# Normalising thirteen pairs while self attention ends, and first similarities ahead of the last projection

### Which function is being tuned?

```python
x = _layernorm(x + _L0_attn_ref(x, Wq, Wk, Wv, Wo, bo, proj))   # self attention by random features
x = _layernorm(x + _L0_xattn_ref(x, ctx, w_sim, b_sim, W_qv, b_qv))
x = _layernorm(x + _L0_ffn_ref(x, ...))                          # 8 experts, 2 for each row
...
def _L0_xattn_ref(encoder_hc, decoder_hq, ...):                  # hc: 56 rows, hq: 1500 context rows
    Sim = (encoder_hc @ w1)[:, :, None] + (decoder_hq @ w2)[:, None, :] \
          + jnp.einsum('bid,bjd->bij', encoder_hc * w3, decoder_hq) + b_sim[0]
    A = jax.nn.softmax(Sim, axis=2)
    hq_hat = jnp.einsum('bij,bjd->bid', A, decoder_hq)
    ...
```

### What was edited?

Four things change. The moments, the square root and the reciprocals are taken in two parts: pairs 0 to 12 (`EARLY`) while self attention's last pairs are still under way, pairs 13 to 15 within the cross-attention loop, with ScalarE's table loads after `cross(2)`. The normalised rows of pairs 0 and 1 are turned together into bank 5 and copied by one operation. The similarities of pair 0 are issued ahead of the last output projection, and the context groups of pair 1 behind it; the orders on VectorE and ScalarE follow. At the start, the second query/key weight is loaded on ScalarE's queue and the two constants of the output projection on SyncE's. Hunks that only count a semaphore one higher are left out.

```diff
@@ -417,14 +417,14 @@
         ATTENTION_CONSTS = 7
         POOL_CONSTS = 17
         WARM = 5
+        EARLY = PAIRS - 3
         XT_PARTS = [(0, 1), (1, 4), (4, PAIRS)]
 
         @block.sync
         def _(sp):
 
             sp.dma_start(projT[:, :], a["projT"]).then_inc(proj_loaded, 16)
-            for i, n in enumerate(("Wq", "Wk")):
-                sp.dma_start(wqk[:, i, :], a["L0_attn_" + n]).then_inc(qk_weights_loaded, 16)
+            sp.dma_start(wqk[:, 0, :], a["L0_attn_Wq"]).then_inc(qk_weights_loaded, 16)
 
             def load_xT(i):
                 first, end = XT_PARTS[i]
@@ -436,6 +436,8 @@
             for dst, src in CONSTS:
                 sp.dma_start(dst, src).then_inc(consts_loaded, 16)
             load_xT(1)
+            for dst, src in OUT_CONSTS:
+                sp.dma_start(dst, src).then_inc(out_weights_loaded, 16)
             sp.wait_ge(zero_made, 1)
             for b in range(2):
                 pads = slice(b * HALF + T, (b + 1) * HALF)
@@ -649,8 +651,7 @@
 
         @block.scalar
         def _(act):
-            for dst, src in OUT_CONSTS:
-                act.dma_start(dst, src).then_inc(out_weights_loaded, 16)
+            act.dma_start(wqk[:, 1, :], a["L0_attn_Wk"]).then_inc(qk_weights_loaded, 16)
             for i in range(2):
                 act.wait_ge(composite, i + 1)
                 act.activation(wfeat[:, i], psF[:, i * HM:(i + 1) * HM], ACT.Copy,
@@ -704,6 +705,10 @@
             def deviations(n, first, end):
                 act.wait_ge(ln_moments, n)
                 act.activation(rstd[:, first:end], mv[:, first:end, 1], ACT.Sqrt, bias=eps5[:, :]).then_inc(ln_deviation, 1)
+
+            def first_turned_x():
+                act.wait_ge(b_x_turned, 2)
+                act.activation(xnT[:, 0:2].rearrange("p t i -> p (t i)"), PS[:, 5, 0:2 * P], ACT.Copy).then_inc(b_xnT, 2)
 
             def turned_x(p):
                 act.wait_ge(b_x_turned, p + 1)
@@ -761,23 +766,26 @@
                     for g in range(NG):
                         exponentials(p + 1, g)
 
+            deviations(1, 0, EARLY)
             mT_copy(PAIRS - 2, 0)
+            ready_table(ACT.Exp)
+            first_turned_x()
             act.wait_ge(pool_consts, POOL_CONSTS)
             turned_ctx(0, 0, 0)
             turned_ctx(0, 0, 2)
             mT_copy(PAIRS - 1, 1)
             turned_ctx(0, 0, 4)
-            deviations(1, 0, PAIRS)
             turned_ctx(1, 1, 0)
-            turned_x(0)
-            ready_table(ACT.Exp)
             turned_ctx(1, 1, 2)
-            turned_x(1)
+            exponentials(0, 0)
             turned_ctx(1, 1, 4)
-            for g in range(NG):
-                exponentials(0, g)
+            exponentials(0, 1)
+            exponentials(0, 2)
             for p in range(PAIRS):
                 cross(p)
+                if p == 2:
+                    deviations(2, EARLY, PAIRS)
+                    ready_table(ACT.Exp)
             kept_hq(PAIRS - 1)
             hq_turned(PAIRS - 1)
 
...
@@ -986,12 +994,16 @@
                 if not before(t, 2):
                     turn_merged(t - 2, k)
 
+            def first_turn_x(p):
+                pe.wait_ge(b_xn, p + 1)
+                pe.transpose(PS[:, 5, p * P:(p + 1) * P], xn[:, p], ident[:, :]).then_inc(b_x_turned, 1)
+
             def turn_x(p):
                 pe.wait_ge(b_xn, p + 1)
                 if p >= 3:
                     pe.wait_ge(b_hqT, p - 2)
-                elif p >= 1:
-                    pe.wait_ge(b_xnT, p)
+                else:
+                    pe.wait_ge(a_res, PAIRS)
                 pe.transpose(psO, xn[:, p % 2], ident[:, :]).then_inc(b_x_turned, 1)
 
             def turn_ctx(p, k, g):
@@ -1046,6 +1058,9 @@
                     pe.wait_ge(b_xw, p + 1)
                     pe.wait_ge(b_ctx_even, 3 * p + 3)
                     pe.wait_ge(b_ctx_odd, 3 * p + 3)
+                    if p == 0:
+                        pe.wait_ge(a_squared, PAIRS)
+                        pe.wait_ge(a_v_kept, 2 * PAIRS)
                 if not before(p, 1):
                     pe.wait_ge(b_exp, NG * (p - 1) + g + 1)
                 for b in range(2):
@@ -1082,30 +1097,24 @@
             out_projection(PAIRS - 3, 1)
             numerators(PAIRS - 2, 0)
             kv_and_turn(PAIRS - 1, 1)
+            for p in range(2):
+                first_turn_x(p)
             pe.wait_ge(a_shifted, 2 * PAIRS)
             turn_ctx(0, 0, 0)
+            turn_ctx(0, 0, 1)
             turn_merged(PAIRS - 2, 0)
-            turn_ctx(0, 0, 1)
+            turn_ctx(0, 0, 2)
             out_projection(PAIRS - 2, 0)
-            turn_ctx(0, 0, 2)
+            turn_ctx(0, 0, 3)
             numerators(PAIRS - 1, 1)
-            turn_ctx(0, 0, 3)
+            turn_ctx(0, 0, 4)
+            turn_ctx(0, 0, 5)
             turn_merged(PAIRS - 1, 1)
-            turn_ctx(0, 0, 4)
-            out_projection(PAIRS - 1, 1)
-            turn_ctx(0, 0, 5)
-            for g in range(2):
-                turn_ctx(1, 1, g)
-            pe.wait_ge(a_res, PAIRS)
-            pe.wait_ge(a_squared, PAIRS)
-            turn_x(0)
-            for g in range(2, 4):
-                turn_ctx(1, 1, g)
-            turn_x(1)
-            for g in range(4, 6):
-                turn_ctx(1, 1, g)
             for g in range(NG):
                 similarities(0, g)
+            out_projection(PAIRS - 1, 1)
+            for g in range(6):
+                turn_ctx(1, 1, g)
             for p in range(PAIRS):
                 cross(p)
             turn_hq(PAIRS - 1)
@@ -1422,6 +1431,11 @@
                     for g in range(NG):
                         maxima(p + 1, g)
                     row_maxima(p + 1)
+                if p == 0:
+                    dve.wait_ge(a_stats, PAIRS)
+                    moments(EARLY, PAIRS).then_inc(ln_moments, 1)
+                if p == 4:
+                    inverse_deviations(2, EARLY, PAIRS)
                 if p + 3 < PAIRS:
                     norm1(p + 3)
                     row_term(p + 3)
@@ -1429,33 +1443,31 @@
             for t in range(PAIRS):
                 attention(t, t % 4)
 
+            dve.wait_ge(a_stats, EARLY)
+            moments(0, EARLY).then_inc(ln_moments, 1)
             residual(PAIRS - 3, 1)
             merged(PAIRS - 2, 0)
             keep_kv(PAIRS - 1, 1)
-            dve.wait_ge(a_stats, PAIRS - 2)
-            moments(0, PAIRS - 2)
+            inverse_deviations(1, 0, EARLY)
+            norm1(0)
+            norm1(1)
             residual(PAIRS - 2, 2)
+            dve.wait_ge(late_loaded, 16 * len(LATE))
+            similarity_weights(0)
             turned_ctx(0, 0, 1)
+            similarity_weights(1)
             merged(PAIRS - 1, 1)
             turned_ctx(0, 0, 3)
+            turned_ctx(0, 0, 5)
             residual(PAIRS - 1, 3)
-            dve.wait_ge(a_stats, PAIRS)
-            moments(PAIRS - 2, PAIRS).then_inc(ln_moments, 1)
-            turned_ctx(0, 0, 5)
-            inverse_deviations(1, 0, PAIRS)
-            norm1(0)
-            norm1(1)
-            dve.wait_ge(late_loaded, 16 * len(LATE))
-            turned_ctx(1, 1, 1)
-            similarity_weights(0)
             row_term(0)
-            turned_ctx(1, 1, 3)
-            similarity_weights(1)
             row_term(1)
-            turned_ctx(1, 1, 5)
             for g in range(NG):
                 maxima(0, g)
             row_maxima(0)
+            turned_ctx(1, 1, 1)
+            turned_ctx(1, 1, 3)
+            turned_ctx(1, 1, 5)
             norm1(2)
             row_term(2)
             for p in range(PAIRS):
...
```

More of the change, by code:

```diff
@@ L790, in deviations_z @@
                 part = slice(q * QT, (q + 1) * QT)
-                act.wait_ge(ln_moments, q + 2)
+                act.wait_ge(ln_moments, q + 3)
                 act.activation(rstd[:, part], mv[:, part, 1], ACT.Sqrt, bias=eps5[:, :]).then_inc(ln_deviation, 1)
@@ L901, in last_rows @@
                 last.then_inc(o_rows_act, 1)
-            deviations(6, 0, QT)
+            deviations(7, 0, QT)
             for q in range(1, PAIRS // QT):
-                deviations(q + 6, q * QT, (q + 1) * QT)
+                deviations(q + 7, q * QT, (q + 1) * QT)
                 last_rows(q - 1)
@@ L1502, in norm2 @@
                 part = slice(q * QT, (q + 1) * QT)
-                inverse_deviations(q + 2, q * QT, (q + 1) * QT)
+                inverse_deviations(q + 3, q * QT, (q + 1) * QT)
                 dve.scalar_tensor_tensor(out=shift[:, part], in0=mv[:, part, 0], scalar=-1.0, in1=rstd[:, part],
@@ L1726, in last_norm @@
                 part = slice(q * QT, (q + 1) * QT)
-                inverse_deviations(q + 6, q * QT, (q + 1) * QT)
+                inverse_deviations(q + 7, q * QT, (q + 1) * QT)
                 dve.scalar_tensor_tensor(out=shift[:, part], in0=mv[:, part, 0], scalar=-1.0, in1=rstd[:, part],
```

### What does the profiler show before the change?

One profiled execution on the slowest core, in us unless ns is written; L12 is line 12 of the kernel. 1 busy time (PEld: TensorE's weight loads), 2 busy tenths in 40 slices (PEclk: granted clock), 3 DMA queues, 4 the chain that ended last, 5 costly groups with the idle time before them and its releaser, 6 DMA issues.

```text
span 450.9 us, 10353 instructions
## 1 busy us (share of the span) xinstructions
PE 382.2 (85%) x3237; PEld 301.2 (67%) x3238; DVE 311.9 (69%) x967; ACT 228.9 (51%) x590; POOL 138.2 (31%) x189
## 2 busy tenths in 40 slices
PE   7699999987999999999999898441399999999700
PEld 4366656664777888778886665340399999999700
DVE  2699999976777666776566336779467777777626
ACT  2355565555544555544554315453166666666504
POOL 4341112200000100001100120306746777776441
PEclk9899999999999999999999999755599999999955
DMA  6999910000365556665550150411111111112063
GB/s 135 212 256 220 381 50 1 1 1 1 85 178 152 139 148 186 167 185 140 138 138 1 42 146 0 133 55 12 25 33 40 43 48 45 48 40 49 17 185 83
DMA packets 33972, 44.64 MB, mean 99 GB/s; under 512 B 12650, under 2 KB 26733, under 8 KB 33932
## 3 DMA queue, kind: packets, MB, share of 16 engines
q1 hardware_dynamic: 31404, 39.72, 33.8%
q0 software_dynamic: 2240, 4.28, 3.8%
q10 hardware_dynamic: 288, 0.13, 0.1%
HBM read 38.74 MB, written 5.70 MB: 99 GB/s over the span
## 4 chain that ended last, share of the span: by engine, by line
PE 77%; DVE 8%; DMA 4%; ACT 3%; POOL 3%; issue 2%; SPq 2%; DVEq 0%; ACTq 0%; POOLq 0%
PE PS L1236 14%; PE PS L1052 9%; PE PS L1033 9%; PE PS L1005 9%; PE PS L1246 7%; PE PS L980 6%; PE PS L1017 4%; PE PS L936 4%; PE PS L1122 2%; PE PS L971 2%; PE PS L947 2%; PE PS L929 2%; POOL turned L614 2%; DMA wide<-in_x 2%; DMA wide<-expert_rows 1%
## 5 line engine op out<-in xcount | busy, mean ns | idle before, releaser
L1236 PE MATMUL PS<-xgT,arena 128*128 128x128 f32 x560 | 70.3, 280 | 0.0
L1236 PEld LDWEIGHTS PS<-xgT,arena 128*128 128x128 f32 x560 | 67.5, 197 | 0.0
L731 ACT ACTIVATE mid<-PS,nm 128x500 f32<-128x500 f32 x48 | 31.9, 673 | 55.2 <-DVE nm L1391 55.2
L1378 DVE COPY turned<-PS 128x500 f32<-128x500 f32 x48 | 32.5, 677 | 37.2 <-PE PS L1005 37.1
L1005 PE MATMUL PS<-ident,arena 125*128 125x125 f32 x384 | 51.2, 274 | 2.3 <-ACT turned L717 1.6
L1033 PEld LDWEIGHTS PS<-arena,mid 125*64 125x64 f32 x768 | 43.0, 137 | 8.4 <-issue 8.3
L1005 PEld LDWEIGHTS PS<-ident,arena 125*128 125x128 f32 x384 | 41.3, 141 | 7.4 <-issue 2.7
L875 ACT ACTIVATE turned<-PS,b1c 128x128 f32<-128x128 f32 x140 | 39.9, 368 | 11.6 <-PE PS L1236 10.1
L1033 PE MATMUL PS<-arena,mid 125*64 125x128 f32 x768 | 44.7, 273 | 0.0
L568 POOL TENSOR_TENSOR rm_all<-rs,nm 128x1 f32<-128x1 f32 x16 | 3.7, 234 | 133.7 <-DVE nm L1391 133.7
L1672 DVE SCALAR_TENSOR_TENSOR turned<-PS,b1c,turned 128x128 f32<-128x128 f32 x140 | 39.4, 344 | 7.3 <-PE PS L1236 3.9
(11 more groups left out here) (218 smaller groups left out, 667.8 us busy)
## 6 DMA issues: line engine op xcount, KB each, us to landing
arena<-in_ctx SPq DMA_DIRECT2D x32, 672.0 KB
w1s<-in_L_ffn_W SPq DMA_DIRECT2D x8, 512.0 KB, 7.0
arena<-in_ctx SPq DMA_DIRECT2D x32, 78.0 KB
arena<-in_L_ffn_W SPq DMA_DIRECT2D x8, 256.0 KB, 4.9
x_rows<-xnT SPq DMA_DIRECT2D x2, 1024.0 KB, 7.0
wide<-expert_rows SPq DMA_DIRECT2D x8, 256.0 KB, 5.9
wide<-in_x SPq DMA_DIRECT2D x2, 448.0 KB
out<-wide SPq DMA_DIRECT2D x8, 112.0 KB
```

Source lines behind the costliest of these rows:

```text
L1236: last = pe.matmul(PS[:, 1 + 2 * u + half, c * P:(c + 1) * P], w1t[:, u, half * F + c * P:half * F + (c + 1) * P], xgT[:, u], start=True, ...
```

### How fast was the old version?

| what | before |
|---|---|
| median of three runs (lowest, highest) | 450.33 us (449.41, 450.72) |
| the profiled execution's own time | 452.93 us |
| span of its profile | 450.9 us |
| TensorE busy | 382.2 us, 85% |
| VectorE busy | 311.9 us, 69% |
| ScalarE busy | 228.9 us, 51% |
| GpSimd busy | 138.2 us, 31% |
| TensorE's share of the chain that ended last | 77% |

### What was predicted before the run?

The prediction took three busy engines waiting for one another, none full, to bound the transition, and TensorE the cross-attention loop from 119 us. Terms of 8.3, 2.3 and 0.4 us summed to plus 11: 461.2 us, range 455.5 to 465.5.

### Did it help?

Change in run time: +3.9%.

The change makes the kernel slower. Its six runs have a median of 468.25 us (465.74 to 470.59), beside 450.13 us (449.41 to 451.07) for the kernel before on the same chips: a ratio of 1.0388, with a 95% interval of 1.0362 to 1.0413. The ratio is formed over the runs and not from the two medians, which lie 18.1 us apart; as a share of 450 us it is 17.5 us. The profiled execution took 469.22 us; its span is 467.2 us, 16.3 more than the span of before.

The account below looks back on a forecast made before the run.

Parts of the forecast that it names:

- the sum itself: Whole kernel: plus 8.3 us in the transition, 2.3 in the third cross-attention round, 0.4 at the start; sum plus 11.
- The chain over ScalarE: Transition: ScalarE's copy of pair 14's merged rows precedes the Exp load; first context copy at 100.6 us, was 95.7.
- The first similarities: Cross attention's start: behind one chain of groups, projection 14 and copies, they start at 108.1 us, not at 105.36.
- The transition's waits: Self to cross attention: engines wait serially; context groups that ran at 111.67 us start near 120: plus 8.3.
- The projection behind the similarities: Transition: projection 15 and its residual precede the maxima; the negated maximum ends near 114.9 us instead of 109.0.
- The second root: After cross(2): two table loads and two short operations, 3.1 us on ScalarE, about 1 hidden; plus 2.3.
- The start: Program start: one more transfer is issued ahead of the rows that the bias waits for; plus 0.4 us.
- The way to the other side: Last statistics to similarities: waits overlap, TensorE fills gaps, about 4 of 5.3 us vanish, 448 us; chance of faster 0.08.

### Why was the prediction wrong?

The direction was right and the size wrong: 461.2 us was forecast, with an upper end of 465.5, and 468.25 measured; slower by 11 us was forecast, by 17.5 (3.88% of 450; 18.1 between the medians) measured.

**The step that failed** is the sum itself: every duration in it was taken from rows of the kernel before in which TensorE's granted clock was 1.00, and put into a stretch in which the change leaves TensorE idle; the sum had no term for the clock. There the clock fell to 0.50. With products of zeros in the idle stretches, and no wait taken away, the clock stayed at 1.00 there, the first similarities took 2.73 us and not 5.27, and the kernel ended at 1.0285 times the kernel before, not 1.0388, which is 4.6 us less (uncertain by 1.8). By the traces the missing term is 5.2 us in the transition, the stretch from self attention's last key/value product to cross attention's second similarities, and 1.4 in the round where ScalarE takes the root of pairs 13 to 15. It differs between executions: another trace with the same order in the transition took 1.8 us more there. The Trainium skill, "TensorE: Matmul & The Clock Gate", section "What's actually happening", says that a clock gate halves TensorE's 2.4 GHz when the engine has been idle. The granted clock of 1.00 before the waits and 0.50 behind them agrees.

**The main cause** of the loss is the order in which the transition from self attention to cross attention is now written: three in-order engines wait for one another there, and TensorE's waits halve its clock. Of 16.7 us lost by the end of cross attention's loop in the profiled executions, 11.5 lie there: 32.3 us from the last key/value product to the second similarities, 20.8 before. With TensorE kept busy by products of zeros the stretch took 27.1 us, so 6.3 are waits and 5.2 the clock. Of the waits 4.9 lie between the first and the second similarities, where the last output projection and the six context groups of pair 1 now stand: the kernel before turned twelve groups ahead of the first similarities, in the gaps that the waits leave, and the changed one turns six. The round with the root of pairs 13 to 15 lost 4.0 us, 2.5 of waiting and the work around it (12.1 us at full clock in place of 9.6) and 1.4 of clock; 1.0 us was lost at the start, and 0.2 later.

Point by point:

- *The chain over ScalarE* (copy of the merged rows, Exp load, copy of the turned rows, first context copy) was forecast to put the first context copy at 100.6 in place of 95.7; it ended at 101.0, and 1.0 of that comes from the start, so the chain was 0.6 us quicker than forecast. Moving the Exp load alone into ScalarE's idle time took 2.2 us off the kernel (uncertain by 1.7), and the context copy came 1.5 us sooner, so the place of this load was on the path.
- *The first similarities* were forecast at 108.1 and started at 109.3, the start's 1.0 included, so this looks hit. It is luck: at full clock, with the zeros and almost no loss at the start, they start at 106.9. The forecast had too much waiting there, and the halved clock that it hadn't filled the difference.
- *The transition's waits* were sized at 8.3 us and are 6.3, as measured with the zeros.
- *The projection behind the similarities*: the residual and the row terms behind it were forecast to delay the maxima. With the projection alone put back ahead of the similarities the transition was 2.9 us shorter and the kernel 4.1 us faster (uncertain by 2.3), though its clock fell too. This part of the mechanism held.
- *The second root*, that of pairs 13 to 15 with its two table loads, was sized at 2.3 us, though the forecast's own terms, 3.1 us of ScalarE's work with about 1 hidden, give 2.1. The round's growth at full clock is 2.5, seen in the trace of the kernel with the projection put back; in the changed kernel's trace it is 4.0. With an Identity in place of the root and no loads, the round took its usual 9.6 us. The Trainium skill, "ScalarE: Activation LUTs", section "What ACT_TABLE_LOAD costs", has about 1.28 us for the load and 1.38 for a drain with it. The trace has the 1.28; the root starts 0.02 us behind it, so the rows show no drain of that length and the measurement decides.
- *The start* was to cost 0.4 us because the rows to which GpSimd adds the output bias come later. They came 0.1 us later: the addition starts at 15.49 us and did at 15.38. The trace lost 1.0 us all the same. The first products begin 1.2 us sooner (3.86 in place of 5.06), so TensorE waits longer for GpSimd's operation behind that addition, 4.4 us in place of 2.7, its mean clock from 12 to 24 us is 0.72 in place of 0.86, and the first key/value products last 1.95 us in place of 1.30. The traces of the five other kernels with this start differ: in three the first products begin at 4.37 us, the mean clock is 0.86 as before, and the last key/value product comes at 93.4 to 93.6; in the other two they begin at 3.8 to 3.9, the clock is 0.72 to 0.74, and it comes at 93.9 and 95.0. So one pair of traces doesn't size this term, and the start alone was not run.
- *The way to the other side*, that the waits overlap and 4 us of the path from the last statistics to the similarities vanish, found no support: even with four of the causes eased at once (zeros, the projection ahead, no second root's loads, the Exp load in idle time) the first similarities start no sooner after the last key/value product than before, 12.1 us in both, though only six context groups are turned ahead of them in place of twelve.

What stays open: with those four eased the kernel is still 1.3% slower than the one before (interval 0.9 to 1.7). Its trace is 4.0 us behind at the end of the loop. Of these 3.8 lie between the first and the second similarities: 1.5 in similarities that ran at a lowered clock (4.20 us in place of 2.74), and 2.3 in the stretch behind them, where TensorE turns twelve context groups and the kernel before six. That those six moved groups are the cause of the 2.3 is argued from their place; no run put them back.

### What carries over to other kernels?

A chain of in-order engines is costed twice: once by its waits, and once by what the waits do to TensorE's clock for the products behind them; here the second was nearly as large as the first, 5.2 us beside 6.3. Work that fills a wait is not free to be moved behind it: here the waits stayed, and six context groups that had filled them came on top. Work may be moved earlier only if nothing that another engine waits for comes to stand behind it: a table load belongs into the engine's own idle time, and an operation that feeds a reduction on the path goes ahead of the long products, not behind them. A function table that is left and loaded again in the middle of a loop that TensorE bounds is paid in that loop.

### What did the runs show of the hardware?

TensorE's granted clock fell from 1.00 (2.4 GHz) to 0.50 (1.2 GHz) although no idle stretch was long: the longest single one in the transition was 2.63 us, and with that cut to 1.12 by moving ScalarE's Exp load the clock still went to 0.50, with no wait above 1.47 us in the transition ahead of its fall. Where it falls differs between executions of the same order. In the changed kernel's trace it fell at about 101.7 us, behind waits of 1.46 and 2.63 us. With the last projection put back, an edit that comes later in TensorE's order, it read 1.00 up to 96.5 us and 0.50 from 97.0, behind the wait of 1.46 us and ahead of the one of 2.63. The Trainium skill, "TensorE: Matmul & The Clock Gate", section "Why this matters for your kernels", advises against long idle gaps between bursts of matmuls. The trace agrees that gaps cost the clock, and here these shorter ones did.

Products of zeros that nobody reads held the clock at 1.00 in the transition, and the kernel with 27 more products in its program (54 more in the trace's count) was 4.6 us faster.

And making an early stage quicker can slow the next: at the start of the program the products of the projection with the first weights began 1.2 us sooner (3.86 us in place of 5.06), and TensorE then waited longer for data that came no sooner, with a lower clock behind the wait (0.72 in place of 0.86 from 12 to 24 us). Of the six traces with the new start, the three that began these products by 3.9 us show a clock of 0.72 to 0.74 there, the three that began them at 4.37 show 0.86. No run isolates the start.
